# Wider squares, row sums out of the group-sum copy, new instruction lists and no clock-keeping matmuls in a gated residual kernel

**Trace summary.** The page is one execution under the profiler, slowest core; times in us unless marked ns, Lnnn a source line. Parts: engine busy times, 40 slices in busy tenths (PEclk is TensorE's granted clock), DMA queues, the critical chain, the costliest instruction groups (busy, mean ns, idle before and its releaser), DMA issues.

```text
span 201.6 us, 3362 instructions; the slowest of 8 cores (194.6 to 201.6 us)
## 1 busy us (share of the span) xinstructions
PE 147.8 (73%) x1251; PEld 62.3 (31%) x1251; DVE 120.0 (60%) x328; ACT 88.7 (44%) x225; POOL 55.8 (28%) x58
## 2 busy tenths in 40 slices
PE   0399899977776899999998999989999501127300
PEld 0133445512221352653535352343543100001000
DVE  0077972002752677942665856995758899889600
ACT  2003030003684898798898866688102620003200
POOL 0000101002100224202202025950206999008920
PEclk9999999696997875999699589987959955555555
DMA  6999999999999999967999999999102784707996
GB/s 149 305 307 324 364 317 250 158 355 338 324 331 334 328 329 347 408 218 179 272 394 297 226 338 356 382 357 353 58 0 106 309 367 178 314 5 278 365 386 248
DMA packets 13177, 56.72 MB, mean 281 GB/s; under 512 B 852, under 2 KB 2388, under 8 KB 13028
## 3 DMA queue, kind: packets, MB, share of 16 engines
q1 hardware_dynamic: 12872, 56.30, 83.5%
q10 hardware_dynamic: 288, 0.19, 0.4%
HBM read 30.80 MB, written 25.69 MB: 280 GB/s over the span
## 4 chain that ended last, share of the span: by engine, by line
PE 36%; DMA 22%; DVE 15%; SPq 9%; ACT 7%; POOL 4%; issue 2%; POOLq 1%; ACTq 0%; DVEq 0%
DMA xs<-x 22%; PE sums_ps L331 7%; PE net_bank L489 6%; PE net_bank L408 6%; SPq L251 5%; ACT marks L589 5%; PE spread_ps L475 5%; PE net_bank L441 5%; DVE marks L788 4%; PE stat_bank L381 4%; DVE small L790 4%; POOL xs L711 4%; DVE xs L748 3%; SPq L281 1%; DVE small L799 1%
## 5 line engine op out<-in xcount | busy, mean ns | idle before, releaser
L489 PE MATMUL net_bank<-count_consts 128*128 128x512 f16 x145 | 44.5, 434 | 9.2 <-DMA count_consts<-count_table 8.6
L589 ACT ACTIVATE marks<-xs,small 128x784 uint8<-128x784 f32 x48 | 45.6, 951 | 1.3
L748 DVE TENSOR_TENSOR xs<-xs,spread_ps 128x784 f32<-128x784 f32 x42 | 38.6, 966 | 9.8 <-PE spread_ps L475 9.7
L788 DVE TENSOR_SCALAR_CACHE_REDUCE marks<-gates,small 128x392 uint8<-128x392 f32 x40 | 24.8, 621 | 24.3 <-ACT gates L626 23.0
L331 PE MATMUL sums_ps<-xs,consts 128*32 128x392 f32 x256 | 29.7, 560 | 5.1 <-DMA xs<-x 5.1
L711 POOL TENSOR_TENSOR xs<-xs,w_sb 128x784 f32<-128x784 f32 x14 | 25.5, 1847 | 11.1 <-ACT w_sb L647 11.1
L475 PE MATMUL spread_ps<-masks,count_consts 128*128 128x392 bf16 x64 | 21.5, 409 | 7.3 <-DVE xs L748 3.8
L759 DVE BATCH_NORM_STATS2 masks<-xs 128x6 f32<-128x392 f32 x32 | 15.4, 554 | 13.8 <-DMA xs<-x 13.8
L711 POOL TENSOR_TENSOR xs<-xs,gate_copy 128x784 f32<-128x784 f32 x8 | 14.9, 1864 | 27.5 <-ACT gate_copy L647 27.5
L489 PEld LDWEIGHTS net_bank<-count_consts 128*128 128x128 f16 x145 | 13.6, 110 | 26.5 <-issue 9.4
L647 ACT COPY w_sb<-spread_ps 128x392 f32<-128x392 f32 x14 | 6.4, 491 | 28.6 <-PE spread_ps L475 28.6
(11 more groups left out here) (67 smaller groups left out, 138.2 us busy)
## 6 DMA issues: line engine op xcount, KB each, us to landing
xs<-x SPq DMA_DIRECT2D x16, 1568.0 KB, 28.2
out<-xs SPq DMA_DIRECT2D x18, 784.0 KB, 8.9
out<-xs SPq DMA_DIRECT2D x5, 1568.0 KB, 6.1
w_sb<-w SPq DMA_DIRECT2D x1, 2352.0 KB, 30.5
out<-xs SPq DMA_DIRECT2D x5, 392.0 KB, 3.6
w_sb<-w SPq DMA_DIRECT2D x2, 784.0 KB, 36.1
out<-xs SPq DMA_DIRECT2D x1, 1176.0 KB, 6.5
w_sb<-w_rest SPq DMA_DIRECT2D x2, 392.0 KB, 36.4
```

What stands on the lines that cost most here:

```text
L489: t.matmul(bank[:, :], before, before.unsqueeze(1).to_broadcast([P, 4, P]), start=True, stop=True)
L589: sc.activation(unread, xs[:, n % SLOTS, t2, lo:lo + CUT // 2], ACT.Square, bias=minus_shift[n % 2], accum_out=squares[n % 2][:, j:j + 1]) ...
L748: v.tensor_tensor(values, values, gate, ALU.add).then_inc(added, 1)
L788: v.tensor_scalar(ties, gates[:], value, None, ALU.is_lt, ALU.add, accum_out=below).then_inc(counted, 1)
```

**Starting point.**

| | before |
|---|---|
| median of 3 executions (lowest, highest) | 202.2 us (202.1, 203.28) |
| profiled execution: own time / span of its slowest core | 203.39 us / 201.6 us |
| spans of the other cores | 194.6 to 197.8 us |
| mean granted TensorE clock, slowest core / others | 0.809 / 0.827 to 0.852 |
| busy: PE, DVE, ACT, POOL | 147.8, 120.0, 88.7, 55.8 us |
| data moved by DMA | 56.72 MB, 83.5% of 16 engines' span in the main queue |

**Task.**

```python
# x: (64, 256, 56, 56) f32; W1: (196, 3136); W2: (3136, 196)
g = x.reshape(64, 32, 8, 56, 56)                       # group norm, 32 groups of 8 channels
gn = ((g - mean(g)) / sqrt(var(g) + 1e-5)).reshape(x.shape)
y = mean(gn, axis=1).reshape(64, 3136)                 # mean over the channels, per pixel
y = sigmoid(relu(y @ W1.T) @ W2.T)                     # one gate per pixel
idx = argsort(abs(y), axis=1)[:, :1568]                # the lower half of each image's gates
y[rows, idx] = 0
return x + y.reshape(64, 1, 56, 56)                    # the gate is added to all 256 channels
```

**Patch.** Four things. A square covers 1568 numbers instead of 784, so that an image takes 4 instead of 8. The separate copy of the group sums is gone: the activation that makes the row sums writes the group sums at the same time, half an image at a time, into two buffers. The copies of gates for GpSimd use 4 buffers of their own. All lists are laid out anew, with other cuts of the stores and other adds on GpSimd (0, 11, 10 and 4 of the 16 of each pair, for 2, 5, 9 and 6), image 2 is loaded ahead of most of the weights, and TensorE's list has no `W`.

```diff
-PARTS = 8
+PARTS = 4
+COPY_BUFFERS = 4
-STORE_ENDS = ((2, 4, 6, 8), (2, 4, 6, 8), (2, 4, 6, 8), (4, 8), (1, 4, 8), (4, 8), (1, 2, 4, 6, 8), (2, 4, 6, 7, 8))
-ON_POOL = ((2, 4), (2, 6, 7, 10, 15), (2, 5, 7, 10, 11, 12, 13, 14, 15), (2, 5, 7, 10, 13, 15))
+STORE_ENDS = ((1, 2, 4, 6, 8), (1, 2, 4, 7, 8), (1, 3, 4, 8), (2, 4, 5, 6, 7, 8), (2, 4, 6, 8), (4, 5, 6, 7, 8), (1, 2, 4, 6, 7, 8), (2, 4, 5, 8))
+ON_POOL = ((), (5, 6, 7, 8, 9, 10, 11, 12, 13, 14, 15), (2, 4, 7, 8, 10, 11, 12, 13, 14, 15), (2, 8, 10, 13))
...
-            def sum_rows(n, h=1):
+            def sum_rows(n, h):
                 act.wait_ge(sums_made, 2 * n + h + 1)
-                if n:
-                    act.wait_ge(means_made, n)
-                    act.wait_ge(*last_unread)
-                last_unread[:] = rows_summed, rows_until(n, h)
-                if n < EARLY:
-                    sc.activation(unread.rearrange("p (b n) -> p b n", b=2), sums_ps[:, :, 0:PIECE],
-                                  ACT.Copy, accum_out=row_sums[:, 0:1]).then_inc(rows_summed, 1)
-                else:
-                    sc.activation(unread[:, 0:PIECE], sums_ps[:, h, 0:PIECE],
-                                  ACT.Copy, accum_out=row_sums[:, h:h + 1]).then_inc(rows_summed, 1)
+                if n >= 2:
+                    act.wait_ge(pixels_made, n - 1)
+                sc.activation(group_sums[:, n % 2, h * PIECE:(h + 1) * PIECE], sums_ps[:, h, 0:PIECE],
+                              ACT.Copy, accum_out=row_sums[n % 2][:, h:h + 1]).then_inc(rows_summed, 1)
...
-            def keep_sums(n):
-                if n:
-                    act.wait_ge(pixels_made, n)
-                sc.copy(group_sums[:].rearrange("p (b n) -> p b n", b=2),
-                        sums_ps[:, :, 0:PIECE]).then_inc(sums_kept, 1)
...
             def square(n, first, end):
-                    h, t2, s = j // 4, j % 4 // 2, j % 2
+                    h, t2 = j // 2, j % 2
...
-                    sc.activation(unread, xs[:, n % SLOTS, t2, lo:lo + CUT // 2], ACT.Square,
+                    sc.activation(unread, xs[:, n % SLOTS, t2, h * CUT:(h + 1) * CUT], ACT.Square,
                                   bias=minus_shift[n % 2], accum_out=squares[n % 2][:, j:j + 1]).then_inc(squared, 1)
...
             # SyncE's list, its start
-            [(L, 0, 0), (L, 0, 1), (L, 1, 0), (L, 1, 1), (W1,), (WE,), (W2, 0, 0),
-             (W2, 0, 1), (W2, 1, 1), (W2, 1, 0), (L, 2, 0), (L, 2, 1), (L, 3, 0), (L, 3, 1),
+            [(L, 0, 0), (L, 0, 1), (L, 1, 0), (L, 1, 1), (L, 2, 0), (W1,), (WE,), (L, 2, 1),
+             (W2, 0, 0), (W2, 0, 1), (W2, 1, 1), (W2, 1, 0), (L, 3, 0), (L, 3, 1), (L, 4, 0),
...
             # TensorE's list, the stretch from the end of pair 2's search to pair 3's
-                 (T, 2, 4), (W, 4), (M, 7), (W, 3), (T, 2, 5), (W, 6), (T, 2, 6), (W, 6), (T, 2, 7), (V, 7),
-                 (W, 3), (T, 2, 8), (W, 3), (X, 7, 0, 3), (T, 2, 9), (X, 7, 3, 7), (W, 2), (T, 2, 10),
-                 (L1, 3, 0, 7), (SP, 2, 0, 3), (H, 3), (SP, 2, 3, 4), (L2, 3, 0, 1), (SP, 2, 4, 6),
-                 (L2, 3, 1, 2), (SP, 2, 6, 7), (L2, 3, 2, 3), (SP, 2, 7, 9), (L2, 3, 3, 4), (SP, 2, 9, 12),
-                 (T, 3, 0), (SP, 2, 12, 15), (T, 3, 1), (SP, 2, 15, 16), (T, 3, 2), (T, 3, 3), (T, 3, 4),
+                 (X, 6, 5, 6), (SP, 1, 8, 10), (X, 6, 6, 7), (T, 2, 3), (SP, 1, 10, 12), (M, 7), (T, 2, 4),
+                 (V, 7), (T, 2, 5), (SP, 1, 12, 14), (T, 2, 6), (X, 7, 0, 1), (T, 2, 7), (X, 7, 1, 4),
+                 (T, 2, 8), (X, 7, 4, 7), (T, 2, 9), (L1, 3, 0, 2), (T, 2, 10), (L1, 3, 2, 5), (SP, 1, 14, 15),
+                 (L1, 3, 5, 6), (SP, 1, 15, 16), (L1, 3, 6, 7), (SP, 2, 0, 2), (H, 3), (SP, 2, 2, 4),
+                 (L2, 3, 0, 2), (SP, 2, 4, 6), (L2, 3, 2, 3), (SP, 2, 6, 7), (L2, 3, 3, 4), (SP, 2, 7, 8),
+                 (T, 3, 0), (SP, 2, 8, 11), (T, 3, 1), (T, 3, 2), (SP, 2, 11, 12), (T, 3, 3), (T, 3, 4),
```

More of the change, by code:

```diff
@@ L29 @@
 BITS, STEPS = 3, 10
[L30 removed]
+PARTS = 4
 SPREADS = 3
[L32 to L33 removed]
+SMALL = 6 + 2 + QUARTERS + PARTS + 2 + 2 * ROWS + 1 + 2 * (PARTS + 4)
+BATCHES = ((0, 1), (2, 3), (4, 5), (6, 7))
+FIRST_ADD = tuple(sum(len(batch) for batch in BATCHES[:b]) * PIECES for b in range(len(BATCHES) + 1))
+BATCH_OF = {n: (b, a) for b, batch in enumerate(BATCHES) for a, n in enumerate(batch)}
+COPY_BUFFERS = 4
 EARLY = 2
[L35 to L36 removed]
+STORE_ENDS = ((1, 2, 4, 6, 8), (1, 2, 4, 7, 8), (1, 3, 4, 8), (2, 4, 5, 6, 7, 8), (2, 4, 6, 8), (4, 5, 6, 7, 8), (1, 2, 4, 6, 7, 8), (2, 4, 5, 8))
+ON_POOL = ((), (5, 6, 7, 8, 9, 10, 11, 12, 13, 14, 15), (2, 4, 7, 8, 10, 11, 12, 13, 14, 15), (2, 8, 10, 13))
 def constants():
@@ L118, in columns @@
             return small[:, taken - n:taken]
-        row_sums, below, value = columns(2), columns(1).bitcast(F16)[:, 0:1], columns(1)
+        row_sums = [columns(2) for _ in range(2)]
+        below, value = columns(1).bitcast(F16)[:, 0:1], columns(1)
         candidate = value.bitcast(I32)
@@ L217, in adds_before, with pair_of_add, stores_of @@
             pooled = sum(len(on_pool[p]) for p in range(pair)) + sum(j in on_pool[pair] for j in range(i))
[L218 to L242, removed]
+            return FIRST_ADD[pair] + i - pooled, pooled
+        def pair_of_add(j):
+            pair = sum(first <= j for first in FIRST_ADD[1:])
+            return pair, j - FIRST_ADD[pair]
+        def stores_of(n, h):
+            ends = STORE_ENDS[n]
+            return sum(first // (PIECES // 2) == h for first in (0,) + ends[:-1])
         block = ctx.enter_context(nc.Block())
@@ L251, in load, with store @@
                 sp.dma_start(xs[:, n % SLOTS, :, cols], x_v[n, :, :, cols]).then_inc(loaded[n % SLOTS][h], 16)
-            def store(pair, a, first, last):
+            def store(n, first, last):
+                pair, a = BATCH_OF[n]
                 by_vector, pooled = adds_before(pair, a * PIECES + last)
@@ new lines, in until_loaded @@
+            def until_loaded(n, h):
+                sp.wait_ge(loaded[n % SLOTS][h], 16 * (n // SLOTS + 1))
+            L, LA, S, W1, WE, W2, WL = load, load_anew, store, load_w1, load_w2_ends, load_w2, until_loaded
+            for task, *args in [(L, 0, 0), (L, 0, 1), (L, 1, 0), (L, 1, 1), (L, 2, 0), (W1,), (WE,), (L, 2, 1),
+                               (W2, 0, 0), (W2, 0, 1), (W2, 1, 1), (W2, 1, 0), (L, 3, 0), (L, 3, 1), (L, 4, 0),
+                               (L, 4, 1), (L, 5, 0), (L, 5, 1), (S, 0, 0, 1), (S, 0, 1, 2), (S, 0, 2, 4),
+                               (S, 0, 4, 6), (S, 0, 6, 8), (LA, 6, 0), (S, 1, 0, 1), (S, 1, 1, 2), (LA, 6, 1),
+                               (S, 1, 2, 4), (LA, 7, 0), (S, 1, 4, 7), (S, 1, 7, 8), (LA, 7, 1), (S, 2, 0, 1),
+                               (S, 2, 1, 3), (S, 2, 3, 4), (S, 2, 4, 8), (S, 3, 0, 2), (S, 3, 2, 4),
+                               (S, 3, 4, 5), (S, 3, 5, 6), (S, 3, 6, 7), (S, 3, 7, 8), (S, 4, 0, 2),
+                               (S, 4, 2, 4), (S, 4, 4, 6), (S, 4, 6, 8), (S, 5, 0, 4), (S, 5, 4, 5),
+                               (S, 5, 5, 6), (S, 5, 6, 7), (S, 5, 7, 8), (S, 6, 0, 1), (S, 6, 1, 2),
+                               (S, 6, 2, 4), (S, 6, 4, 6), (S, 6, 6, 7), (S, 6, 7, 8), (S, 7, 0, 2),
+                               (S, 7, 2, 4), (S, 7, 4, 5), (S, 7, 5, 8)]:
@@ L298, in _ @@
                 for h in range(2):
-                    stores = sum(stores_of(n // 2, n % 2, h) for n in range(slot, images, SLOTS))
+                    stores = sum(stores_of(n, h) for n in range(slot, images, SLOTS))
                     sp.wait_ge(stored[slot][h], 16 * stores)
@@ L325, in sums_of @@
                     pe.wait_ge(loaded[n % SLOTS][b], (n // SLOTS + 1) * 16)
-                    if b == 0 and n:
-                        pe.wait_ge(sums_kept, n)
+                    if n:
+                        pe.wait_ge(rows_summed, 2 * (n - 1) + b + 1)
                 for q in range(QUARTERS):
@@ L342, in pilot @@
             def pilot(n):
-                pe.wait_ge(rows_summed, rows_until(n, 0))
+                pe.wait_ge(rows_summed, 2 * n + 1)
                 take_bank(pilots_kept, n - EARLY + 1)
-                t.matmul(mean_ps, row_to_channels, row_sums[:, 0:1], start=True, stop=True)
-                every_quarter(mean8_ps, row_to_rows, row_sums[:, 0:1]).then_inc(pilots_made, 1)
+                t.matmul(mean_ps, row_to_channels, row_sums[n % 2][:, 0:1], start=True, stop=True)
+                every_quarter(mean8_ps, row_to_rows, row_sums[n % 2][:, 0:1]).then_inc(pilots_made, 1)
             def means(n):
-                pe.wait_ge(rows_summed, rows_until(n, 1))
+                pe.wait_ge(rows_summed, 2 * n + 2)
                 take_bank(means_kept, n + 1)
                 if n < EARLY:
-                    t.matmul(mean_ps, row_to_channels, row_sums[:, 0:1], start=True, stop=True)
-                    every_quarter(mean8_ps, row_to_rows, row_sums[:, 0:1]).then_inc(means_made, 1)
-                    return
```

(64 more changed lines are left out.)

144 lines of the change are left out of this document (38 added, 106 removed).

**Outcome.** New time over old: 1.096, so slower.

The kernel after takes 222.3 us (221.6 to 224.0), the kernel before on the same chip 202.6 us: a ratio of 1.096, with a 95% interval of 1.091 to 1.101. It is slower by some 19 us.

A forecast was written before the change was run, and what follows sets the result against it. A chain through all engines sets the end, its last gates held by TensorE's in-order list. 202.2 - 12 (fillers) - 2 (squares, copies) + 5 (clock) = 193, another microsecond from lists: 192 us, 183 to 203 at 8 in 10.

The forecast's parts named there:

- The denser lists and the earlier searches may give another microsecond: Over the newly ordered lists and searches: perhaps 1 us more saved, taking the sum from 193 to 192 us.
- The tail stays as it is: After the last search: unchanged; VectorE has 12 last adds for 10, 1.9 us more, GpSimd, the later one, two fewer.
- 12 us of fillers off the chain, 5 us given back by the clock: TensorE: removing 145 fillers saves about 12 us of chain; clock 0.75 for 0.83 adds about 5 us to useful matmuls.
- 2 us for squares and copies: ScalarE: squares of twice the width at half the count, and no copies of group sums, save 2 us on the path.
- Weights behind image 2 cost nothing at the end: Load order: first gates later by an estimated 5 us or more, counted as nothing because first adds wait for later loads.
- The way to the other side that I named: Clock at 0.5 for most of the middle: useful matmuls grow some 30 us, 14 saved, about 212 us; slower overall 0.17.

**Why the prediction was wrong.**

The kernel became slower, 222.3 us for 202.6 (ratio 1.096, 1.091 to 1.101), where 192 us was forecast. The main cause is the new lists, 14 of the 19 us: the kernel after with the old lists took 208.9 us. The missing fillers (the clock-keeping matmuls `W`) cost 7 us. Wide squares and merged sums gave back some 2 us, which is within the noise. The forecast had 1 us gained by the lists, 7 by the fillers and 2 by the squares. So two terms missed, by some 15 and 14 us.

- "The denser lists and the earlier searches may give another microsecond": they cost 14. On the median of the eight cores the mask of pair 1 was done at 127.2 us instead of 117.0 with the old lists, so 10 us were lost by then. Nothing was won after that: the search of pair 2 with its mask took 34.7 us for 34.5, and the rest 54.1 for 53.2. In the search of pair 1 TensorE's ordered list stood still in front of sums of images 6 and 7 whose loads had not landed, 3 to 8 us for 0 to 2 with the old lists. That this is all of the 10 us is not shown.
- "The tail stays as it is": right (22.2 us for 21.6). But I read GpSimd's new share there alone, where it fell from 6 adds to 4, and not in pair 1, where it rose from 5 to 11. Costing an add at 0.97 us on VectorE and nothing on GpSimd, as long as GpSimd was not last, is the step that failed in the search of pair 2. GpSimd's adds lie over that search and stall instructions of VectorE that meet them: an XOR (exclusive or) of one column took 1.82 us instead of 0.15, the running sum over 392 columns, the scan, 2.63 instead of 1.03. With GpSimd's 11 adds of pair 1 narrowed to 8 columns the kernel took 209.1 us instead of 222.3. From gates to mask the pair then took 18.3 us instead of 28.9 on the same core number, and VectorE was busy for 14.9 us instead of 27.3 in the same 62 instructions, so the time went inside VectorE's instructions and not in waits between them. So the new lists moved six adds of pair 1 from VectorE to GpSimd and the stretch became no shorter. With five adds on GpSimd instead of eleven, six more on VectorE and no work left out, a sister of the kernel (sums of images 6 and 7 later, adds and stores first) went from 221.3 to 216.6 us, and its stretch between the two masks from 39.5 to 34.1. The kernel before bore the sign: its XOR had a mean of 340 ns and a median of 156, and the longest took 1804.
- The Trainium skill states this on the page SBUF — State Buffer, section Who interferes with whom: a VectorE instruction with two inputs in SBUF contends with a GpSimd instruction that reads SBUF. The section also says that a plain `tensor_scalar` can contend, when its operands meet the conditions of a mode that uses both port pairs, and that the form which also writes out its accumulator does not. The trace agrees: VectorE's adds, which take one input from PSUM, kept 966 ns in both kernels, and the compare that writes its accumulator kept 621 ns, while the plain compare went from 0.42 to 1.88 us.
- "12 us of fillers off the chain, 5 us given back by the clock": the sign of the sum was wrong. Taking only the fillers out of the kernel before made it 210.6 us, ratio 1.036 (1.025 to 1.047). The clock did not go to 0.75 but to 0.70 on the mean of the eight cores, and was at 0.59 from 100 to 125 us on the slowest; the useful matmuls grew by 25.5 us (103.3 to 128.8). Some of the time that the fillers had filled came back as waiting: TensorE's wait for VectorE's marks ahead of the counts grew from 14.2 to 23.2 us, so the fillers' share of the chain was no saving.
- On the same point the Trainium skill, page TensorE: Matmul & The Clock Gate, section HAM oscillation — how this bites in real kernels, describes waits between bursts that send the array back to half rate, so that each burst starts slow. The trace agrees: with fillers the sums' matmul took 560 ns on the mean, without them 722.
- "2 us for squares and copies": nothing contradicts it. Squares went from 48 x 951 to 24 x 1602 ns, and the kernel with all but the new lists was 0.011 below the one without fillers, inside their intervals.
- "Weights behind image 2 cost nothing at the end": right as far as one run shows. The first gates came 11.6 us late; putting the weights first again brought 5.9 us of that back and gave 222.0 us for 222.3.
- The way to the other side that I named, a clock of 0.5 through the middle, pointed at the smaller of the two causes. Its time of 212 us was also mis-added: 30 us lost and 14 saved on 202.2 make 218.

Still open is what makes up the 10 us ahead of the search of pair 2. Moving the sums of images 6 and 7 to later places brought the mask of pair 1 from 127.2 to 123.0 us, but made the stretch to the mask of pair 2 longer, 41.7 us for 34.7, and the kernel took 223.8 us; with adds and stores first as well it took 221.3. With GpSimd's adds narrowed, the same moves lengthened that stretch from 23.9 to 30.2 us and the kernel by 5 us. The moved sums of image 7 stand in that stretch, and VectorE's wait for TensorE's totals there went from 0.4 to 4.6 us on core 0. The pieces do not simply add, and those above are taken in one order of undoing.

**What to carry to other kernels.**

Work moved to GpSimd is not free where it overlaps small VectorE instructions in a serial loop: count a meeting as up to the whole length of the GpSimd instruction, and put GpSimd's work where VectorE does adds out of PSUM or waits. A run that takes work away shows what that work costs, and not that the change brought this cost: hold the same stage of the old order beside it. Filler matmuls can be on the chain of waits and still pay; judge them by the useful matmuls at both levels of the clock, or by a run without them. When all lists are new, compare the stages one by one (here by the times of the four sigmoids and of the masks) before asking for a cause.

**What the runs showed of the hardware.**

- The stall by GpSimd does not scale with VectorE's instruction: one column of int32 (0.15 us alone) and instructions of 392 columns (the scan, the plain compare) were each held until about the end of the GpSimd add of 1.84 us, and lost 1.5 to 1.7 us. GpSimd gave a little too: one add took 2.04 us instead of 1.84.
- 145 fillers, 44.5 us of TensorE, held the mean clock of each core between 0.81 and 0.85; without them it was between 0.67 and 0.76 and the useful matmuls took 25% longer, for 7 us of kernel time.
- A transfer's wait in SyncE's list also holds back the stores behind it: stores of image 1 issued at 97.1 us, right behind a load, landed 16.8 us later, and the wait for them held the next stores back to 118 us.
